# A host-transposed x and plain f32 K, V and Q projections in a decoder layer on eight cores

## What was changed

The host also passes x transposed (2 MB more to load), in tiles of 128 rows. The K and V tiles are no longer centred and transposed on the chip: the transposed tile is the operand as it is loaded, and the mean over the 512 inputs is taken off the K/V weights instead, once, with a product with a matrix of 1/512 and four subtractions. Products of all nine tiles are plain f32 with raw operands, four matmuls a tile, no halves of x, Wk, Wv or Wq being made. DVE rotates keys straight out of PSUM with three operations (the swap of halves is an access pattern), where POOL had four and ACT a copy; the scale 1/std comes in where the rotated keys, the queries and the values are written. Projections go round three PSUM banks. The own tile moves one place forward, the order of loads changes, the FFN weights are asked for later in POOL's list (after the statistics of steps 5, 7 and 8, where it was 0, 2 and 4), and Wo waits for the last statistics. The stages after the projections are the same but for where the last two key tiles are turned.

```diff
 OWN = "own"
-SEQ = [0, 1, 2, 3, 4, OWN, 5, 6, 7]
+SEQ = [0, 1, 2, 3, OWN, 4, 5, 6, 7]
 OWN_AT = SEQ.index(OWN)
-TILE_STEP = [s for s, t in enumerate(SEQ) if t != OWN]
+STEP = {t: s for s, t in enumerate(SEQ)}
+NORMED = [0, 1, OWN, 2, 3, 4, 5, 6, 7]
+SLOT = {t: n for n, t in enumerate(NORMED)}
 
...
-QT_BANK = [4, 7, 2, 3]
-QE_ACT = [(0, 0), (2, 0), (2, 1), (3, 0), (1, 0), (1, 1)]
-QE_DVE = [(0, 1), (3, 1)]
+PROJ_BANK = [4, 5, 7]
+MEAN_BANK, OWN_T_BANK, OWN_BANK = 0, 2, 3
+QT_BANK = [0, 1, 2, 3]
+QE_ACT = [(0, 0), (0, 1), (1, 1), (2, 0), (2, 1), (3, 0)]
+QE_DVE = [(1, 0), (3, 1)]
 
 
...
+    pe += [("WARM", 13, TURNED[1]), ("WMEAN",)]
+    dve += [("LN", 0), ("MEAN", 0), ("VAR", 0)] + [("WC", k) for k in range(HT)] + [("LN", 1)]
+    pool += [("LN", 0)]
+    for s, t in enumerate(SEQ):
+
+        pe.append(("PJ", t))
+        if s == 2:
+            pe.append(("XT",))
+            act.append(("XC",))
+        if s == OWN_AT + 2:
+            pe.append(("QT", 0))
+            act += [("QE", *at) for at in QE_ACT[:2]]
+        if s == OWN_AT + 3:
+            pe.append(("QT", 1))
+        if t == OWN:
+            dve += [("QM", 0), ("QM", 1), ("QA", 0), ("QA", 1)]
+            act += [("QH", 0), ("QH", 1)]
+        else:
+            dve.append(("KM", t))
+            act.append(("V", t))
+        if s + 1 <= last:
+            dve += [("MEAN", s + 1), ("VAR", s + 1)]
+            pool.append(("LN", s + 1))
+            if NORMED[s + 1] == OWN:
+                dve.append(("XN",))
+        if t != OWN:
+            dve.append(("KA", t))
+            act.append(("KH", t))
+        if s == OWN_AT + 1:
             dve += [("QL", 0), ("QL", 1)]
-        if r in (0, 2, 4):
-            pool.append(("GU", r // 2))
-
-    pe += [("QT",), ("KT", TT - 2)]
-    act.insert(act.index(("QH", 1)), ("PO", last))
-    act.insert(act.index(("KE", TT - 3)), ("QE", *QE_ACT[0]))
-    act += [("KH", TT - 2)] + [("QE", *at) for at in QE_ACT[1:3]] + [("KH", TT - 1), ("QE", *QE_ACT[3]), ("KE", TT - 2), ("KE", TT - 1)] + [("QE", *at) for at in QE_ACT[4:]]
-    dve += [("QE", *QE_DVE[0]), ("KL", TT - 2), ("QE", *QE_DVE[1]), ("KL", TT - 1)]
+        if s and SEQ[s - 1] != OWN and s < last:
+            dve.append(("KL", SEQ[s - 1]))
+        if s + 2 <= last:
+            dve.append(("LN", s + 2))
+        if s >= 2 and SEQ[s - 2] != OWN:
+            pe.append(("KT", SEQ[s - 2]))
+            act.append(("KE", SEQ[s - 2]))
+        if s == OWN_AT + 2:
+            dve += [("QE", *at) for at in QE_DVE[:1]]
+        if s == OWN_AT + 3:
+            act += [("QE", *at) for at in QE_ACT[2:]]
+            dve += [("QE", *at) for at in QE_DVE[1:]]
+        if s in (5, 7, 8):
+            pool.append(("GU", (5, 7, 8).index(s)))
+
+    act += [("KE", TT - 2), ("KE", TT - 1)]
+    dve.append(("KL", TT - 2))
...
+        def turn(raw, with_cos, with_sin, table):
+            def tab(k):
+                return table(k).unsqueeze(1).broadcast_to([P, count, HD])
+
+            def swapped(a):
+                return a.rearrange("p (h two d) -> p h two d", two=2, d=half)[:, :, ::-1]
+
+            nc.vector.tensor_tensor(heads(with_cos), heads(raw), tab(0), ALU.mult)
+            return nc.vector.tensor_tensor(with_sin.rearrange("p (h two d) -> p h two d", two=2, d=half), swapped(raw),
+                                           tab(1).rearrange("p h (two d) -> p h two d", two=2), ALU.mult)
...
             load(wkv_raw[:], w_kv, wkv_loaded)
-            load(ident_sb[:], ident, ident_loaded)
-            load(x_tile(1), x[1], x_loaded[1])
-            load(rope_k_sb[:], rope_k, rope_k_loaded)
-            for s in range(2, len(SEQ)):
-                if s == 3:
+            for t in NORMED:
+                if t == 3:
                     load(wq_raw[:], w_q, wq_loaded)
-                load(x_tile(s), x_own if SEQ[s] == OWN else x[SEQ[s]], x_loaded[s])
-                if s == OWN_AT:
+                if t != OWN:
+                    load(xT[:, t], x_t[t], xT_loaded[t])
+                load(x_tile(t), x_own if t == OWN else x[t], x_loaded[t])
+                if t == 0:
+                    load(rope_k_sb[:], rope_k, rope_k_loaded)
+                if t == OWN:
+                    load(ident_sb[:], ident, ident_loaded)
                     load(rope_q_sb[:], rope_q, rope_q_loaded)
             load(mask_sb[:, S - 2 * P:S], mask_s, masks_loaded)
             load(late_raw[:], late_key, masks_loaded)
+
+            sp.wait_ge(stats_ready, len(SEQ))
+            load(wo_raw[:], wo, wo_loaded)
             load(up_sc[:], up_scale, scales_loaded)
             load(gate_sc[:], gate_scale.partition_broadcast(P), scales_loaded)
             load(down_sc[:], down_scale.partition_broadcast(P), scales_loaded)
-
...
+                if kind == "XC":
+                    act.wait_ge(xt_done, 1)
+                    nc.scalar.copy(own_T[:].rearrange("p k q -> p (k q)"), bank[OWN_T_BANK][:]).then_inc(own_T_ready, 1)
+                elif kind == "V":
+
+                    t = item[1]
+                    act.wait_ge(kmul_ready, t + 1)
+                    act.wait_ge(rstd_ready, SLOT[t] + 1)
+                    nc.scalar.activation(v_sb[:, t, :, 0:HD], proj_bank(t)[:, KW:2 * KW].rearrange("p (g d) -> p g d", d=HD), ACT.Copy,
+                                         scale=rstd[:, SLOT[t]:SLOT[t] + 1]).then_inc(v_ready, 1)
                 elif kind == "KE":
...
+                elif kind == "WC":
+
                     k = item[1]
...
+                    dve.wait_ge(w_mean_done, 1)
+                    nc.vector.tensor_tensor(wkv[:, k], wkv_raw[:, k], bank[MEAN_BANK][:, 0:2 * KW], ALU.subtract).then_inc(wkv_ready, 1)
...
+                elif kind == "KM":
+                    t = item[1]
+                    dve.wait_ge(proj_done, STEP[t] + 1)
+                    if t == 0:
+                        dve.wait_ge(rope_k_loaded, 16)
+                    if t >= 2:
+                        dve.wait_ge(krot_ready, t - 1)
+                    turn(proj_bank(t)[:, 0:KW], k_cos[:, t % 2], k_sin[:, t % 2], lambda k: rope_k_sb[:, k, t]).then_inc(kmul_ready, 1)
+                elif kind == "KA":
+                    t = item[1]
+                    dve.wait_ge(kmul_ready, t + 1)
+                    if t >= 2:
+                        dve.wait_ge(khi_ready, t - 1)
+                        dve.wait_ge(klo_ready, t - 1)
+                    nc.vector.tensor_tensor(k_rot[:, t % 2], k_cos[:, t % 2], k_sin[:, t % 2], ALU.add).then_inc(krot_ready, 1)
                 elif kind == "KL":
...
+                elif kind == "WMEAN":
+                    pe.wait_ge(const_ready, 2)
+                    pe.wait_ge(wkv_loaded, 16)
+                    for k in range(HT):
+                        op = mm(bank[MEAN_BANK][:, 0:2 * KW], mean_w[:], wkv_raw[:, k], k == 0, k == HT - 1)
+                    op.then_inc(w_mean_done, 1)
...
+                    t = item[1]
+                    if t == OWN:
+                        pe.wait_ge(own_T_ready, 1)
+                        pe.wait_ge(wq_loaded, 16)
+                    else:
+                        pe.wait_ge(xT_loaded[t], 16)
+                        if t >= len(PROJ_BANK):
+                            pe.wait_ge(v_ready, t - len(PROJ_BANK) + 1)
+                            pe.wait_ge(kmul_ready, t - len(PROJ_BANK) + 1)
+                    for k in range(HT):
+                        if t == 0:
+                            pe.wait_ge(wkv_ready, k + 1)
+                        op = mm(proj_bank(t), own_T[:, k] if t == OWN else xT[:, t, k], wq_raw[:, k] if t == OWN else wkv[:, k], k == 0, k == HT - 1)
+                    op.then_inc(proj_done, 1)
...
+        "x_t": x.reshape(TT, P, HT, P).transpose(0, 3, 2, 1),
```

More of the change, by code:

```diff
@@ L93, in score @@
             dve.append(("S", g, part))
[L95 to L144, removed]
-            dve += [("QL", 0), ("QL", 1)]
-        if r in (0, 2, 4):
-            pool.append(("GU", r // 2))
@@ L171, in schedule @@
         score(g, part)
-        if g or part > 1:
+        if part > 1:
             pe.append(("WARM", 2, TURNED[0]))
         else:
-            pe.append(("KT", TT - 1))
+            pe.append(("KT", TT - 2 + g))
+        if (g, part) == (0, 1):
+            dve.append(("KL", TT - 1))
     act += looks[:4]
@@ L240, with decoder_layer @@
 SLOW = [(kind, n, which) for kind, n in FFN if kind != "T" for which in ((0, 1) if kind == "GU" else (0,))]
-def decoder_layer(nc, x, x_own, w_kv, w_q, wo, ffn_gu, ffn_down, gate_scale, up_scale, down_scale, mask_s, late_key,
+def decoder_layer(nc, x, x_t, x_own, w_kv, w_q, wo, ffn_gu, ffn_down, gate_scale, up_scale, down_scale, mask_s, late_key,
                   ident, rope_k, rope_q, out):
@@ L261, in decoder_layer @@
         no_data = sb("no_data", [P, BANK], BF16)
+        mean_w = sb("mean_w", [P, P])
         NORMS = len(SEQ) + 3
@@ L281, in decoder_layer @@
         with ExitStack() as st:
[L282 to L285, removed]
```

(161 more changed lines are left out.)

49 lines of the change are left out of this document (2 added, 47 removed).

## The program it belongs to

```python
q = (ln(x) @ Wq.T)          # 32 heads of 16
k = (ln(x) @ Wk.T)          # 8 heads of 16
v = (ln(x) @ Wv.T)
q, k = rope(q), rope(k)     # a * cos + rotate_half(a) * sin
attn = softmax(causal(q @ k.T / 4)) @ v      # 4 query heads to a key head
x = x + ln(attn @ Wo.T)
h = silu(ln(x) @ gate.T) * (ln(x) @ up.T)    # gate, up: integers * scale
return x + ln(h @ down.T)
```

## Baseline

| | before |
|---|---|
| median of 3 runs | 127.92 us (127.65 to 136.84) |
| the profiled execution, its time | 127.4 us |
| its span on the slowest core | 125.5 us (others from 124.0) |
| PE busy in the span | 104.4 us (83%) |
| DVE busy | 94.1 us (75%) |
| ACT busy | 69.5 us (55%) |
| POOL busy | 42.1 us (34%) |
| moved by DMA | 18.04 MB |
| PE clock granted, 10 to 15 us | 0.55 of full speed |
| PE clock granted, 15 to 60 us | 1.00 of full speed |

### One profiled run, no edit

The page is one execution under the profiler, slowest core; times in us unless marked ns, Lnnn a source line. Parts: engine busy times, 40 slices in busy tenths (PEclk is TensorE's granted clock), DMA queues, the critical chain, the costliest instruction groups (busy, mean ns, idle before and its releaser), DMA issues.

```text
span 125.5 us, 2122 instructions; the slowest of 8 cores (124.0 to 125.5 us)
## 1 busy us (share of the span) xinstructions
PE 104.4 (83%) x708; PEld 75.5 (60%) x708; DVE 94.1 (75%) x215; ACT 69.5 (55%) x137; POOL 42.1 (34%) x74
## 2 busy tenths in 40 slices
PE   5544978989778897989999998997995999999910
PEld 2133967879667443757755686644552688889800
DVE  5419699967996899999999689996597243637462
ACT  4040677856677997959853399968760122315100
POOL 7814189988958106990000000000004500000020
PEclk9975699999999999999999999999999999999997
DMA  3999989799999999999400000000000000000002
GB/s 86 153 302 297 289 288 283 154 285 309 338 340 334 311 324 366 332 343 338 170 0 0 0 0 5 0 3 0 5 0 0 5 8 0 0 0 0 0 0 84
DMA packets 3900, 18.04 MB, mean 144 GB/s; under 512 B 688, under 2 KB 1456, under 8 KB 2992
## 3 DMA queue, kind: packets, MB, share of 16 engines
q0 software_dynamic: 720, 11.01, 27.1%
q1 hardware_dynamic: 3168, 6.87, 20.0%
HBM read 17.62 MB, written 0.26 MB: 143 GB/s over the span
## 4 chain that ended last, share of the span: by engine, by line
PE 51%; DVE 23%; DMA 9%; ACT 6%; issue 6%; SPq 2%; DVEq 0%; POOL 0%; ACTq 0%
PE bank L957 28%; PE score L957 15%; DMA x_sb<-x 9%; DVE score L795 5%; DVE stats L721 3%; PE score L973 3%; SPq L473 2%; DVE xn L752 2%; PE bank L1056 2%; DVE wq_lo L761 2%; PE bank L973 2%; ACT prob L664 2%; DVE xT_lo L779 2%; DVE m_hl L801 1%; DVE k_st L775 1%
## 5 line engine op out<-in xcount | busy, mean ns | idle before, releaser
L524 POOL TENSOR_TENSOR rstd<-var_eps,expo 128x1 f32<-128x1 f32 x12 | 8.1, 672 | 65.8 <-DVE var_eps L729 65.8
L795 DVE CUSTOM_DVE_ANT_0 score<-score,mask_sb 128x512 f32<-128x512 f32 (+3 forms) x32 | 25.7, 846 | 2.0 <-PE score L957 1.9
L664 ACT ACTIVATE prob<-bank 128x512 f32<-128x512 f32 (+2 forms) x40 | 19.8, 558 | 5.3 <-PE bank L957 4.8
L957 PE MATMUL bank<-qT,kT 128*128 128x512 f32 (+3 forms) x64 | 16.0, 339 | 0.5 <-ACT qT L656 0.5
L957 PE MATMUL bank<-no_data 128*128 128x512 bf16 x45 | 14.0, 431 | 2.7 <-issue 1.4
L957 PE MATMUL score<-kT,qT 128*128 128x512 f32 (+1 forms) x48 | 15.3, 400 | 0.6 <-DVE rowmax L795 0.3
L973 PE MATMUL bank<-ident_sb,xn 128*128 128x128 f32 x36 | 6.7, 316 | 7.3 <-DVE xn L752 4.3
L957 PEld LDWEIGHTS bank<-qT,kT 128*128 128x128 f32 x64 | 10.7, 191 | 3.5 <-ACT prob L664 1.5
L973 PEld LDWEIGHTS bank<-ident_sb,xn 128*128 128x128 f32 x36 | 4.5, 157 | 9.9 <-DVE xn L752 6.3
L677 ACT ACTIVATE looked<-w_gu_first 128x1024 bf16<-128x1024 f32 x9 | 9.5, 1057 | 0.2
L957 PEld LDWEIGHTS score<-kT,qT 128*128 128x128 f32 x48 | 7.3, 190 | 3.3 <-issue 3.1
(11 more groups left out here) (140 smaller groups left out, 242.8 us busy)
## 6 DMA issues: line engine op xcount, KB each, us to landing
w_gu_first<-ffn_gu POOLq DMA_DIRECT2D x3, 2048.0 KB, 17.8
w_down<-ffn_down POOLq DMA_DIRECT2D x1, 3584.0 KB, 22.5
x_sb<-x SPq DMA_DIRECT2D x8, 256.0 KB, 10.6
wq_raw<-w_q SPq DMA_DIRECT2D x1, 1024.0 KB, 10.6
wo_raw<-wo SPq DMA_DIRECT2D x1, 1024.0 KB, 14.7
w_gu_last<-ffn_gu POOLq DMA_DIRECT2D x1, 1024.0 KB, 14.2
gate_sc<-gate_scale SPq DMA_DIRECT2D x1, 896.0 KB, 12.2
wkv_raw<-w_kv SPq DMA_DIRECT2D x1, 512.0 KB, 6.5
```

The source lines that it names most:

```text
L524: nc.gpsimd.tensor_tensor(rstd[:, slot:slot + 1], var_eps[:, slot:slot + 1], expo[:], ALU.pow).then_inc(rstd_ready, 1)
L664: nc.scalar.activation(prob[:, g % CG, PROB_AT[b]:PROB_AT[b + 1]], bank[SHIFTED[turn % 3]][:, ST_FIRST[b]:ST_FIRST[b] + ST_WIDTH[b]], ACT. ...
L795: op = nc.vector.tensor_tensor_reduce(sc, sc, mask_sb[:, S - width:S], 1.0, -3 * BIG, ALU.add, ALU.max, rowmax[:, g, qb:qb + 1])
L957: return nc.tensor.matmul(o, l, r, start=start, stop=stop)
```

## Measured

Change in run time: +11.5%.

The changed kernel is slower: 1.1145 times the time before (95% interval 1.1086 to 1.1204), with 127.81 us before, so about 142.4 us. In some executions of any of these kernels the cores of one die show a lower granted clock and take longer, as cores 4 and 5 do in the profiled execution of the changed kernel, so such runs, which lift the plain median of the ten to 146.75 us, are left out of every time and ratio here. Where no core is named, readings are taken from core 0, whose span went from 124.5 to 138.6 us.

The account below looks back on a forecast made before the run. The prediction held that the relay between engines and DVE's list, no engine being full, set the projections' pace. First score 5.8 us earlier, less give-backs, left near 5 us: 122.7 us, 119.3 to 126.3 us in 8 of 10 cases.

Parts of the forecast that it names:

- Price of the new products: Projection stage, TensorE: four plain f32 products of 256 columns at 1.8 ns a column, 1.85 us a tile, 3.7 us own tile.
- First score at 35 us: End of the projections: the first score matmul comes at 35 us instead of 40.82 us, a gain of 5.8 us.
- The sum on TensorE's side: Projections: tiles 14.8, own 3.7, key turns 3, query turns and own transposition 2.3; 24 us from 9.5, first score 33.5 us.
- The sum on VectorE's side: Projections: DVE loses low halves and centrings, takes key rotation; some 27 us of work from 7.5 us, first score 35 us.
- Second weight group at about 40 us: Score stage: second FFN weight group expected at about 40 us, so ACT copies first maxima at 43.5 to 44, not 49.04.
- The way named for the other side: Second group lands only at 47 us behind doubled x, Wo and scales; ACT blocks scores until 51.5 us; time 130.4 us.
- The later stages, unchanged, keep it: After the first copy of maxima: the later stages, unchanged, keep the gain of near 5 us.

## Afterwards

### Why the prediction was wrong

Said in advance: 122.7 us (119.3 to 126.3), a gain of 5 us. Measured: about 142.4 us, a loss of 11.45%. The main cause is that ScalarE stood in line behind FFN weights that were now asked for too late: it waited 7.35 us for the second weight group, while TensorE was idle for 7.85 us. With ScalarE's readings of these weights moved behind its first copies, and the loads left as late, the kernel took 134.1 us. The late requests alone, put into the kernel before, cost 8.8 us.

- **Price of the new products: right.** Said: 1.85 us for a tile in plain f32, read from the values product. Measured: 1.73 us. The own tile took 4.2 us where 3.7 us was said, at a granted clock of 0.66 (mean of 20 to 25 us, behind an idle time of 3.17 us). TensorE's work in the stage hardly changed: busy for 25.9 us from 7 us to the first score, 27.2 us before.
- **First score at 35 us: too early.** It came at 38.6 us on core 0, against 40.2 us before. The sum on TensorE's side let products run from 9.5 us without waiting. But the stage now had 2 MB more to load, and the fourth transposed tile, asked for at 7.59 us, landed only at 19.03 us, with TensorE idle for 3.17 us; a later key turn waited 1.60 us for a copy of ScalarE. The sum on VectorE's side, 27 us of work, was too high: it was busy for 20.4 us from 7 us to the first score and waited for tiles of x and for products in the rest.
- **Second weight group at about 40 us: the step that failed.** The mechanism was named, that ScalarE must read three pieces of it ahead of the first copy of maxima; its size was not worked out from rows. The first request was put at 25 us and went out at 31.56 us, since GpSimd asks only after the statistics of the seventh tile. VectorE takes these in one list with the rotations, and there it had waited 2.94 us for a tile of x and 3.14 us for the query product; meanwhile the queues were all but empty from 25 to 30 us (DMA share 0.05, 17 GB/s). The group was asked for at 37.65 us, beside Wo and the scales, and landed 14.65 us later, at 52.3 us. The copy came at 55.93 us where 43.5 to 44 us was said. The way named for the other side had the group at 47 us and the time at 130.4 us: the right mechanism, 5 us too early, and slower was given a chance of only 0.06.
- **"The later stages, unchanged, keep it": wrong.** A second loss arose where nothing had been edited. TensorE's pause at its branch ahead of the FFN grew from 1.39 to 4.65 us, and an instruction packet ran in that very pause; the pause before held none. So TensorE waited for the code behind its jump. Shortening the code that is jumped over, which never runs, brought the pause back to 1.28 us and the time to 137.2 and 138.0 us. Making it longer in the kernel before made 4.60 us of 1.39 and 6.7 us of time. On all cores of these four kernels each pause over 4 us had one instruction packet in it, and none under 2 us had any. The Trainium skill, page "Runtime: NRT & Kernel Launch", section "Instruction fetch mechanics", says that a taken branch whose target lies outside the pages at hand forces a fetch before execution goes on. These packets agree with it. The code that is jumped over is the same before and after the change; what differs is what stands ahead of the branch (the pages count 645 matmuls in all against 708). That this shift alone turned the short pause into the long one is concluded from that, as no run moved the branch alone.
- **The clock.** Each pause also cost the time behind it. TensorE had a granted clock of 0.56 from 50 to 60 us, where the kernel before had 1.00: it was idle up to 56.56 us, and the clock still stood at 0.50 up to 60 us. Core 0 was 7.6 us late at the first copy and 8.9 us at the flag; 12.1 us behind the branch and 14.0 us at the end.

With ScalarE's readings moved and the skipped code shortened, both at once, the kernel took 1.0062 times the time before (1.0024 to 1.0100): the hoped-for gain is not there either. Part of it did arrive, and was lost again. The first score came 0.7 to 5.3 us earlier than on the same core before. But from it to the first copy of maxima the eight cores now took 9.2 to 11.6 us, where each had taken 8.2: on core 0 TensorE waited 2.25 us there for ScalarE's copy of a key tile, as the last two key tiles were now both turned behind the first score. Before, only the last one was, and TensorE waited 0.51 us for it. So that copy, at 48.37 us on core 0 before, stood at 48.06 us; on core 3 it came 4.3 us earlier (49.05 and 44.74 us), nearly the gain that was forecast, and there only 0.9 us of it was left at the flag (94.98 and 94.06 us). What used up the rest in the score stage, in which ScalarE's readings now stood too, was not tested.

Asking for the weights as early as before did not save the change: with the short skipped code as well, that kernel took 136.7 us in one run. Tiles of x, plain and transposed, landed up to 24.3 us after their requests, VectorE waited 9.31 us for one of them, and the first score came at 44.7 us. Whether a request at about 25 us, when the queues ran empty, would have served both was not tried.

### What to carry to other kernels

When a change moves the request for a transfer, work out its landing from the rows: the step that releases the request, the bytes that share the queue, and the first instruction in any engine's fixed list that waits for it, even one that is not urgent itself. Put such readings behind the urgent copy. When instructions are added or taken away ahead of a branch, look at the pause at the branch again: code that never runs can cost time by its length alone.

### What the runs showed of the hardware

- 92 instructions less in the code that is jumped over took TensorE's pause on core 3 from 4.37 to 1.28 us; 200 more in the kernel before took it on core 6 from 1.39 to 4.60 us. On the eight cores of the kernel before it was 1.32 to 1.62 us, without an instruction packet, and on the eight cores of the changed kernel 4.13 to 4.98 us, each with one: two clear levels.
- Such a pause costs more than itself: with the longer skipped code in the kernel before, 3.2 us more of it cost 6.7 us of time. The granted clock behind it was 0.50 up to 104 us and a mean of 0.85 up to 110 us, where it had been 1.00.
- Cores with the same program can differ by several us in a stage: in the kernel with the readings moved and the skipped code shortened the first score stood at 35.50 us on core 3 and at 39.72 us on core 4 (39.59 to 40.82 us on all cores before). TensorE waited 5.3 and 6.9 us there for transposed x; what makes the rest of the difference was not tested.
